# Reordering the first loads and weight turns of a gated graph network kernel

**Trace summary.** The page is one execution under the profiler, slowest core; times in us unless marked ns, Lnnn a source line. Parts: engine busy times, 40 slices in busy tenths (PEclk is TensorE's granted clock), DMA queues, the critical chain, the costliest instruction groups (busy, mean ns, idle before and its releaser), DMA issues.

```text
span 824.6 us, 12117 instructions
## 1 busy us (share of the span) xinstructions
PE 817.5 (99%) x4121; PEld 685.6 (83%) x4121; DVE 669.7 (81%) x1119; ACT 544.0 (66%) x936; POOL 45.8 (6%) x82
## 2 busy tenths in 40 slices
PE   8999999999999999999999999999999999999997
PEld 7888888888888888888888888888888888888886
DVE  6887888888788878888788787888888788887776
ACT  5766667576666667666766577566766567666664
POOL 4111000110001100011000110001100011000000
PEclk9999999999999999999999999999999999999999
DMA  4132454224432344332433334343342433433213
GB/s 166 54 126 77 114 150 139 82 76 127 153 127 76 100 128 129 127 93 90 147 102 128 102 116 129 109 127 113 91 136 93 135 120 102 127 90 111 82 52 103
DMA packets 58750, 91.71 MB, mean 111 GB/s; under 512 B 6512, under 2 KB 38000, under 8 KB 58736
## 3 DMA queue, kind: packets, MB, share of 16 engines
q1 hardware_dynamic: 58160, 90.60, 35.7%
q10 hardware_dynamic: 576, 0.92, 0.3%
HBM read 51.12 MB, written 40.37 MB: 111 GB/s over the span
## 4 chain that ended last, share of the span: by engine, by line
PE 97%; DVE 1%; DMA 1%; ACT 0%; issue 0%; ACTq 0%; DVEq 0%
PE z_ps L760 11%; PE z_ps L766 11%; PE z_ps L762 11%; PE cand_ps L760 11%; PE cand_ps L766 11%; PE cand_ps L762 11%; PE r_ps L760 5%; PE r_ps L766 5%; PE r_ps L762 5%; PE agg_ps L787 5%; PE agg_ps L786 5%; PE agg_ps L790 5%; DMA rows_u<-in_L_gnn_u_w_dram 1%; DVE h_t L745 0%; DVE cand L742 0%
## 5 line engine op out<-in xcount | busy, mean ns | idle before, releaser
L422 ACT ACTIVATE r_gate<-r_gate,gate_bias 128x512 f32<-128x512 f32 x96 | 68.7, 723 | 106.3 <-DVE r_gate L589 106.3
L589 DVE TENSOR_TENSOR r_gate<-r_ps,shared 128x512 f32<-128x512 f32 x96 | 65.3, 685 | 54.9 <-PE r_ps L766 54.8
L413 ACT ACTIVATE agg_hi<-agg_ps 128x512 fp32r<-128x512 f32 x96 | 57.4, 599 | 66.4 <-PE agg_ps L790 66.4
L786 PE MATMUL agg_ps<-adj_hi,nat_hi 128*128 128x256 f32 x376 | 96.5, 280 | 0.0
L787 PE MATMUL agg_ps<-adj_lo,nat_hi 128*128 128x256 f32 x376 | 96.3, 279 | 0.0
L569 DVE TENSOR_TENSOR cand<-z_gate,cand 128x512 f32<-128x512 f32 x94 | 64.6, 688 | 30.9 <-ACT cand L407 30.9
L407 ACT ACTIVATE cand<-cand_ps,gate_bias 128x512 f32<-128x512 f32 x94 | 63.2, 689 | 36.8 <-PE cand_ps L766 36.8
L417 ACT ACTIVATE shared<-z_ps 128x512 f32<-128x512 f32 x96 | 57.1, 594 | 45.0 <-PE z_ps L766 45.0
L599 DVE TENSOR_TENSOR rh_lo<-r_gate,rh_hi 128x1024 fp32r<-128x1024 f32 x48 | 58.8, 1225 | 24.7 <-ACT rh_hi L428 24.3
L762 PE MATMUL z_ps<-state_hi,u_lo 128*128 128x512 f32 x192 | 76.1, 396 | 0.0
L762 PE MATMUL r_ps<-agg_hi,w_lo 128*128 128x512 f32 x192 | 76.0, 396 | 0.0
(11 more groups left out here) (144 smaller groups left out, 1853.3 us busy)
## 6 DMA issues: line engine op xcount, KB each, us to landing
h_scratch<-h_blocks SPq DMA_DIRECT2D x244, 128.0 KB, 2.4
h_rows<-h_scratch SPq DMA_DIRECT2D x47, 512.0 KB, 3.3
x_out<-in_x_dram SPq DMA_DIRECT2D x16, 512.0 KB, 4.2
x_in<-in_x_dram SPq DMA_DIRECT2D x15, 512.0 KB, 5.1
out_dram<-x_out SPq DMA_DIRECT2D x15, 512.0 KB, 2.8
h_t<-h_scratch SPq DMA_DIRECT2D x14, 512.0 KB, 3.3
rows_w<-in_L_gnn_w_w_dram SPq DMA_DIRECT2D x3, 512.0 KB, 6.8
x_in<-in_x_dram SPq DMA_DIRECT2D x2, 256.0 KB, 4.2
```

Source lines behind the costliest of these rows:

```text
L422: nc.scalar.activation(r_gate[:, c], r_gate[:, c], ACT.Sigmoid, bias=gate_bias[:, 1, c:c + 1]).then_inc(r_done, 1)
L589: nc.vector.tensor_tensor(r_gate[:, c], r_ps[c][:], shared[:, c], ALU.add).then_inc(r_pre_done, 1)
L786: pe.matmul(dst, nat_hi[s][:, rc, cols_d], hi["adj"][:, c], start=c == 0, stop=False)
```

**Starting point.**

| | before |
|---|---|
| time, median of 3 | 826.24 us |
| profiled execution, own time | 826.42 us |
| its span in the profile | 824.6 us |
| TensorE matmul busy | 817.5 us (99%) |
| VectorE busy | 669.7 us (81%) |
| ScalarE busy | 544.0 us (66%) |
| GpSimd busy | 45.8 us (6%) |
| chain that ended last, TensorE share | 97% |

**Reference program.**

```python
h = relu(layernorm(x))                        # over the features, eps 1e-5
for _ in range(3):
    a  = einsum('nm,bmd->bnd', adj, h)
    av = concat([a, a], -1)                   # w3, w4, w5 are 256 x 512: their halves can be added
    z  = sigmoid(av @ w3.T + b3 + h @ u3.T + bu3)
    r  = sigmoid(av @ w4.T + b4 + h @ u3.T + bu3)
    hv = tanh(av @ w5.T + b5 + (r * h) @ u5.T + bu5)
    h  = (1 - z) * h + z * hv
out = x + h
```

**Modification.** Graph 0's rows are loaded as two chunks of 128 rows, one at the head of each queue, under one semaphore (which now counts to 32). u5 moves from the ScalarE queue to the SyncE queue, ahead of w4. On TensorE, adj is turned after the wait for the first statistics; u3 is turned between the two hi x hi pairs of graph 0's aggregation, and u5 between those pairs and the products with adj's lo part. The warming matmuls at the start go from 12 to 10 and the later single ones are placed at other waits.

```diff
-        WARM_TURNS = 12
+        WARM_TURNS = 10
...
-            for b in range(GB):
-                sp.dma_start(x_in[0][:, NC * b:NC * (b + 1)], x_groups[0][:, b]).then_inc(first_x_loaded[b], 16)
+            sp.dma_start(x_in[0][:, 0], x_groups[0][:, 0, 0]).then_inc(first_x_loaded[0], 16)
+            sp.dma_start(x_in[0][:, NC:RC], x_groups[0][:, 1]).then_inc(first_x_loaded[1], 16)
+            load_mat("u5")
             load_mat("w4")
...
         def _(act):
+            act.dma_start(x_in[0][:, 1], x_groups[0][:, 0, 1]).then_inc(first_x_loaded[0], 16)
             act.dma_start(rows["adj"][:], adj.rearrange("(p c) k -> p c k", c=2)).then_inc(mat_loaded["adj"], 16)
             act.dma_start(rows["u3"][:], u3_w.rearrange("(p c) k -> p c k", c=2)).then_inc(mat_loaded["u3"], 16)
-            act.dma_start(rows["u5"][:], u5_w.rearrange("(p c) k -> p c k", c=2)).then_inc(mat_loaded["u5"], 16)
...
-            dve.wait_ge(first_x_loaded[0], 16)
+            dve.wait_ge(first_x_loaded[0], 32)
...
                     for d in range(KC):
                         pe.matmul(agg_ps[d][:, cols_b], nat_hi[0][:, rc, P * d:P * (d + 1)], hi["adj"][:, c],
                                   start=rc == 0, stop=False, skip_group_check=True)
+                    if rc == 0:
+                        turn_mat("u3")
                 if b == 0:
+                    turn_mat("u5")
                     pe.wait_ge(mat_lo_set["adj"], 1)
...
             keep_warm(WARM_TURNS)
-            pe.wait_ge(first_x_loaded[0], 16)
-            pe.wait_ge(identity_set, 1)
+            pe.wait_ge(first_x_loaded[0], 32)
             keep_warm(1)
-            turn_mat("adj")
             pe.wait_ge(first_stats_done, NC)
             keep_warm(1)
-            pe.wait_ge(first_var_eps_done, 1)
+            pe.wait_ge(identity_set, 1)
+            turn_mat("adj")
+            pe.wait_ge(first_inv_std_done, 1)
+            keep_warm(1)
+            pe.wait_ge(first_scale_done, 1)
             keep_warm(2)
-            turn_mat("u3")
-            pe.wait_ge(first_scale_done, 1)
-            keep_warm(1)
-            turn_mat("u5")
             pe.wait_ge(mat_hi_set["adj"], 1)
             first_aggregate_hi(0)
```

**Outcome.** Change in run time: +0.27%.

| | before | after |
|---|---|---|
| median, us | 826.21 | 828.40 |
| lowest to highest of 11 executions each, us | 826.05 to 826.38 | 827.78 to 829.32 |
| profiled execution, own time, us | 826.42 | 828.01 |
| its span, us | 824.6 | 826.2 |

The ratio is 1.0027, with a 95% interval of 1.0019 to 1.0036: 2.2 us slower. The lowest execution after is 1.4 us above the highest before, and the spread has grown from 0.33 us to 1.54 us. So the two profiles differ by 1.6 us where the medians differ by 2.2.

What follows compares the result with a forecast made beforehand. TensorE, busy without a break from 8.40 to 800 us, was taken as the bound, so only prologue idle time could be won. 826.24 - 1.0 gave 825.3 us, between 824.8 and 826.3 in 8 cases of 10.

Steps and rivals of the forecast that it cites:

- the work after the leading products: Prologue on TensorE: first product pair 0.24 us, u3's turn 0.48, second pair 0.24, u5's turn 0.48, then adj_lo products.
- is only moved forward: TensorE's unbroken run after the prologue: no new wait seen, so the run starts earlier by the gain, about 1.0 us.
- the first statistics began: Prologue: x's first two chunks over two queues, 0.6 us off 4.50, so statistics start near 3.9 us.
- the shift was ready: Prologue, after the statistics: shift ready near 6.0 us instead of 6.6.
- adj's transfer ended: Prologue loads: adj has 128 KB more ahead of it and lands near 5.15 us.
- ScalarE can take nat_hi only after adj_hi: Prologue on ScalarE: nat_hi waits for adj's turn (0.71 us) and eviction (0.60), which end near 6.5 us.
- The gain of 1.0 us: Prologue idle time on TensorE, 1.15 us before: about 1.0 us of it won, giving 0.12% less time.
- The forecast for that start: Graph 0's products with adj_lo: begin near 8.5 us on the chain, against 9.56 before.
- the first product pair: First hi x hi pair of graph 0's aggregation, ahead of u3's turn: claimed to cost 0.24 us.
- the leading products began: Graph 0's first hi x hi products: their operand nat_hi has its halves at 7.1 and 7.6 us.
- the rival: Unbroken TensorE run: with ten warming products the clock halves for a few microseconds, costing 2 to 3 us, about 828 us.
- a slower outcome: Whole kernel: slower by over 0.2%, chance 0.06; within 0.2% had 0.87, faster by over 0.2% had 0.07.

**Why the prediction was wrong.**

The forecast was 825.3 us, 1.0 us faster; measured were 828.4 us, 2.2 us slower. (To turn a matrix is to transpose it on TensorE; the leading products are the first hi x hi products of graph 0's aggregation; the first state product is the first matmul on the finished state of the first group.)

**The main cause.** In the profiled execution of the changed kernel TensorE works at its lower rate until about 12 us. Up to there four 256-column products take 0.85 us of the chain, from there on 0.47. Since TensorE works without a break from 7.46 us, all of that is on the path. In the kernel before, the rate has risen by 4.5 us: its first product behind the twelve warming ones takes 0.39 us, where the changed kernel's like takes 0.58. Adding four warming products to the changed kernel, which compute nothing, took it from 828.40 to 826.23 us; with two more behind the wait for the shift it took 826.34, with 10 of 11 executions under 826.6. The order of the work was the same in all of them.

**The whole of it is made before the first state product.** Span less the start of that product on the chain of waits is the same everywhere:

| profiled execution | four turns of adj | first state product starts | span | difference |
|---|---|---|---|---|
| kernel before | 0.71 us | 13.33 | 824.6 | 811.3 |
| changed | 1.10 | 14.94 | 826.2 | 811.3 |
| changed, 12 warming products | 0.72 | 12.56 | 823.9 | 811.3 |
| changed, 14 warming products | 1.10 | 13.01 | 824.3 | 811.3 |
| changed, 14, and four instead of two products behind the shift | 1.10 | 13.05 | 824.3 | 811.3 |
| changed, three products instead of one behind the statistics | 0.72 | 12.97 | 824.3 | 811.3 |
| changed, four instead of two products behind the shift | 1.10 | 14.79 | 826.1 | 811.3 |
| before, 10 warming products | 1.06 | 13.24 | 824.5 | 811.3 |

The profiled execution of the kernel before took 826.42 us, more than any of its 11 timed ones. With the same difference, the execution of median time (826.2 us, a span near 824.4) would start its first state product near 13.1; this is an estimate.

**The step that failed.** The prediction priced the work after the leading products with durations of the kernel before (0.24 us for a pair, 0.48 for four turns) and concluded that the run of TensorE "is only moved forward". Those prices hold at the full rate only, and the sum has no term for a late rise of the rate. At the lower one the changed kernel needed 7.48 us from its leading products to the state product; in the profiled execution with 12 warming products, where the rate rose early, the same work took 5.46 us. That is 2.02 us lost, and adj's turn lost another 0.38 (1.11 against 0.73).

**What was right.** The loads moved as forecast or better: the first statistics began at 3.26 us (forecast 3.9), the shift was ready at 5.50 (forecast 6.0), and adj's transfer ended at 4.97 (forecast 5.15). In the other traces of the new order the statistics began at 3.27 to 3.68 and adj's transfer ended up to 5.29. In the changed kernel's profile neither the earlier x nor the earlier shift is on the path: ScalarE can take nat_hi only after adj_hi, as forecast. The gain of 1.0 us exists on the chain of one execution, at 0.77: in the execution of the changed kernel with 12 warming products whose adj was turned in 0.72 us, the products with adj_lo start at 8.79 us against 9.56, and the span is 0.7 us under that of the profiled execution before. Against the median of the kernel before, timed beside it, that execution (825.65 us) is 0.44 us faster, the best of all. The forecast for that start was 8.5. The miss of 0.3 is almost all in the first product pair, which costs 0.48 behind its wait and not 0.24; the leading products began at 7.10, as forecast. A second execution with adj turned at the full rate, with 10 warming products and three singles behind the statistics, took 826.06 us, as the kernel before does: adj had landed 0.31 us later. So in neither execution with the full rate from about 5 us on did the time fall by the forecast 1.0 us.

**The forecast named the rival and gave a slower outcome 6 chances in 100.** It said that with fewer warming products TensorE could run at half rate for a few microseconds, at about 828 us. It took the granted clock, 1.00 throughout the prologue, as the state from which the rate would have to fall. That column was no evidence: it reads 1.00 also from 1.2 to 4.2 us in the kernel before, where the warming products take 415 ns, and in the changed kernel from 8.4 to 12 us, where 19 matmuls start in place of 30. And the rate did not fall; it had not risen yet. The Trainium skill, on the page "TensorE: Matmul & The Clock Gate", in Part 1, says that the array starts at 1.2 GHz and goes to 2.4 GHz once TensorE has been busy, and that two matmuls of N columns start N / 1.2 GHz apart until then. By an estimate from that rule 256 columns are 213 ns; in the trace of the changed kernel with 14 warming products, seven of them span 1.70 us, of which the last takes 0.415, so 214 ns each: the trace agrees.

**Both halves of the change matter.** The executions above 827 us, by order and number of warming products:

| | 12 warming products | 10 |
|---|---|---|
| old order | 2 of 63 | 4 of 11 |
| new order | 7 of 11 | 11 of 11 |

The 63 are the 11 timed against the changed kernel and the 52 beside the experiments. Two products fewer raise the share in the old order too, though its median stays (826.12 us), and the new order raises it with 12. The new order also has less slack: the old one waits for u5 until 8.3 us, so a late rise up to there is hidden (with the old order and 10 products one execution turned u3 in 1.05 us and still took 826.31 us). In the new order the turn of adj is on the path, and so is everything from 7.1 us on.

**What stays open.** Each kernel has one trace, so that the executions in the upper groups had the late rise is inferred: the two kernels whose profiled execution was there (828.01 and 827.90 us) both show it. Why executions of the same kernel differ by 2 us was not tested. The Trainium skill, on the same page and in the same part, says that the moment of the rise depends on where in a window that runs by itself the first matmul falls, and puts the variation at about 500 ns; no trace here shows such a window. The moments seen differ by far more, and not by the number of early products alone: with 14 warming products the rate rose after 6.4 us, in the execution with 12 before 5.1. Which piece of the new order costs early work was not separated either: the idle 0.45 us ahead of adj's turn, the turns of u3 and u5 moved behind 7.4 us, or the idle 0.62 us ahead of nat_hi. Filling either idle time in part, with 10 warming products, gave medians of 827.79 and 827.64 us.

**What to carry to other kernels.**

Where a kernel is bound by TensorE from its first products on, the moment at which TensorE reaches its full rate is on the path, and filler products ahead of it are part of the schedule: removing two, or rearranging the waits among them, can cost more (2.4 us of the chain here) than the load order saves (0.8 us of the chain at best, 0.44 us of the time). Read that moment from the duration of one repeated instruction (415 against 282 ns, four products in 0.85 against 0.47 us), not from the granted clock. A change to a prologue should be timed over many executions: with the new order and 12 warming products 4 of 11 were as good as the old kernel or better, and 7 were 1.4 to 2.7 us worse. And the one execution that is profiled should be placed among the others before its times are compared: here the two profiles differ by 1.6 us and the medians by 2.2.

**What was not expected of the hardware.**

- The granted clock column read 1.00 over stretches in which the same instructions took 1.8 times as long (0.85 against 0.47 us for four products).
- The rate rose at very different moments in profiled executions whose early work differed by a few products: by 4.5 us in the kernel before, between 6.4 and 7.5 us in the changed kernel with 14 warming products, inside the group that started at 11.24 us with 10 warming products and four singles behind the shift, and inside the one at 12.07 us in the changed kernel itself.
- Executions of one kernel differed by up to 3.5 us (825.82 to 829.36, new order, 10 warming products and three singles behind the statistics; that a late rise makes the difference is inferred), while 32 of 33 of the kernel before, run beside them, lay between 825.88 and 826.33 us.
